# Scattering token rows in waited pairs, with four row buffers in the first layer

## The chip, the cores and the metric

The kernel runs on one core of a Trainium2 chip. The metric is the device time of one execution in microseconds (us). All times below come from the timed runs or from one profiled execution of the kernel before.

## The reference

Input is a batch of 16 images, 128 channels by 32 by 32 pixels, in float32. Two layers follow each other. Cut to what matters here:

```python
x = x + conv_moe(ln_c(x))            # layer 0: 4 expert 3x3 convs, top 2 per image, group norm, silu
t = to_tokens(x)                     # 16384 tokens of 128 channels
t = t + ffn_top2(ln_t(t))            # 8 experts of 341, top 2 per token, gated
x = from_tokens(t)
x = x + dynamic_depthwise_conv(ln_c(x))      # layer 1: 9 taps per image and channel
t = to_tokens(x)
t = t + ffn_top1(ln_t(t))            # 8 experts of 512, top 1 per token, with a capacity
return from_tokens(t)
```

Both feed-forward networks are mixtures of experts: a token's normalised row must be brought beside the other rows of its expert. The kernel does that through memory.

## The kernel before

The program has five stages, one after the other, with all engines running their own instruction streams and meeting at semaphores.

- **Stage A**, about 106 to 804 us: the first layer's convolutions, one image per pass of a software pipeline, and the routing of its tokens. 16 images.
- **Stage B**, 804 to 1308 us: the first expert network, 72 tiles of 512 rows.
- **Stage C**, 1308 to 1803 us: the second layer's convolution and its routing, again one image per pass.
- **Stage D**, 1803 to 2083 us: the second expert network, 40 tiles of 512 rows.
- **Stage F**: the sum and the output.

In stages A and C each image has 1024 tokens, 8 for each of the 128 partitions. Its routing works like this. ACT writes the normalised rows into a row buffer (`route_rows` in stage A, `c_rows` in stage C). PE turns them (`route_turn`) and computes the gate's logits (`logits`). DVE picks the experts and works out a slot for every row (`route_choose`, `route_second`, `route_place`; in stage C `choose` and `place_rows`), writes the slots into `slot_i` and raises `slots_known`. POOL's `scatters` then issues indirect DMAs that write the rows to `slot_rows` in memory, 128 rows each. Stage A has two choices per token and so 16 scatters per image (a copy of the rows with another id goes to the second choice); stage C has one choice and 8 scatters.

A row buffer can be written again only when its scatters have landed. Stage A has one buffer for each choice: `row_buffer` gives `k`, so the buffers of image b are those of image b-1. Stage C has one choice and gives `i.u`, the parity of the image.

```python
rows = [tA([TPI, ROW]) for _ in range(2)]
def row_buffer(p, i, k):
    return k if p == "A_" else i.u
```

The order on POOL matters. In stage A's pass for image i, POOL scatters image i-2 (L600), then adds the convolved shared part of image i+1 (`acc0`, L635). In stage C's pass it adds two sets of expert rows into the tokens of image i+2 (`sum_rows`, L646 and L649), scatters image i-2 (L600), and copies the borders of image i+1 (L663 to L668). POOL takes its instructions strictly in this order. In stage C, DVE's pass begins with `choose(i-2)`, then waits for `sum_rows(i+2)`, computes moments (L1817, L1822), adds the turned convolution (L1921), and, woven with other work, places the rows of image i-2; its last instruction before the scatters is L1898. PE's pass of image i+1 waits for the borders.

SP loads the images in stage A (a load of 512 KB each, after `acc0` of two images before), and in `tile_loads` writes fill rows behind each expert's last row, waits until all scatters have landed, and loads tiles of rows. The weights of the second expert network, `wd1_h`, `wd1_l`, `wd2_h` and `wd2_l`, are prepared in the setup and lie untouched until stage D.

Of the kernel before, what the change touches and what calls it, by code (L numbers as in the profile page):

```python
# [32 lines left out]
F32 = mybir.dt.float32  # L33
# [129 lines left out]
def build(nc, a, out):  # L163
    slots = nc.dram_tensor("slot_rows", (SLOTS, ROW), F32, kind="Internal").ap()
    back0 = nc.dram_tensor("ffn0_rows", (2 * TOKENS, C), F32, kind="Internal").ap()
    parked = nc.dram_tensor("conv1_weights", (P, (1 + TAPS) * P), F32, kind="Internal").ap()
    back1 = nc.dram_tensor("ffn1_rows", (TOKENS, C), F32, kind="Internal").ap()

    ctx = ExitStack()
    with ctx:  # L170
# [15 lines left out]

        tokens = sb("tokens", [P, NT, C])
# [10 lines left out]
        wd1_h = sb("wd1_h", [P, E * HID1], F16)  # L198
        wd1_l = sb("wd1_l", [P, E * HID1], F16)
        wd2_h = sb("wd2_h", [P, E * NJ1 * C], F16)  # L200
        wd2_l = sb("wd2_l", [P, E * NJ1 * C], F16)
        work = sb("work", [P, 11800])
        small = sb("small", [P, 2860])
# [82 lines left out]
        slot_i = t([2, TPI], I32)  # L286
# [14 lines left out]

        def row_buffer(p, i, k):

            return k if p == "A_" else i.u
# [107 lines left out]
        def _(sp):  # L412
# [50 lines left out]
            for b in range(2):  # L463
                sp.dma_start(xcm[b], x_img[b]).then_inc(sem(f"x_loaded{b}"), 16)
            with sp.Fori(1, IMAGES // 2) as q:
                for u in range(2):
                    if some(q * 2 + u - 1):
                        sp.wait_ge(sem("A_acc0"), q * 2 + u - 1)
                    sp.dma_start(xcm[u], x_img[bass.ds(q * 2 + u, 1)].rearrange("b c n -> (b c) n")).then_inc(sem(f"x_loaded{u}"), 16)

            def tile_loads(p, n, before, choices):

                sp.wait_ge(sem(p + "table_ready"), 1)
                for e in range(E):
                    at_slot = sp.value_load(tail_i[0:1, e:e + 1], min_val=0, max_val=SLOTS - TILE)
                    sp.dma_start(slots[bass.ds(at_slot, TILE), :].rearrange("(q p) c -> p q c", p=P),
                                   fills).then_inc(sem(p + "tails"), 16)
                sp.wait_ge(sem(p + "tails"), 16 * E)
                sp.wait_ge(sem("zeroed"), 16 * (TOKENS // TILE + 1))
                for k in range(2):  # L480
                    sp.wait_ge(sem(f"{before}scattered_rows{k}"), 16 * NT * choices // 2)
# [21 lines left out]
            tile_loads("B_", TILES0, "A_", 2)  # L503

# [25 lines left out]
            def final(i):  # L530
                nxt = i
                if live(nxt, IMAGES):
                    if some(nxt.b - 1):
                        sp.wait_ge(sem("F_added"), nxt.b - 1)
                    src = back1[bass.ds(nxt.b * PIX, PIX), :]
                    sp.dma_start(zf[nxt.u].rearrange("p (t c) -> p t c", t=TPI),
                                 src.rearrange("(t p) c -> p t c", p=P)).then_inc(sem(f"F_loaded{nxt.u}"), 16)
# [12 lines left out]
        def _(pool_e):  # L550
# [125 lines left out]
        def _(pe):  # L676
# [38 lines left out]
            def route_turn(p, i):  # L715
                pe.wait_ge(sem(p + "rows_ready"), i.b + 1)
                turn(tp, [rows[row_buffer(p, i, 0)][:, tt, 0:C] for tt in range(TPI)]).then_inc(sem(p + "nT_done"), 1)
# [125 lines left out]
            def counts(p):  # L843

                pe.wait_ge(sem(p + "msum"), IMAGES)
                pe.matmul(sm_a[:, 32:32 + E], ones, msum16, start=True, stop=True).then_inc(sem(p + "counts_done"), 1)

            def ffn(p, n, nj, gated, w1, w3, w2):
# [49 lines left out]
                pe.wait_ge(sem(p + "table_ready"), 1)  # L898
# [79 lines left out]
            counts("C_")  # L978
            ffn("D_", TILES1, NJ1, False, (wd1_h, wd1_l), None, (wd2_h, wd2_l))
# [13 lines left out]
        def _(act):  # L993
# [20 lines left out]
            def route_rows(p, i):  # L1014
# [8 lines left out]
                normalise(p, i, lambda tt: rows[buf][:, tt, 0:C], tok, row_stats, "rows_ready")  # L1023
# [20 lines left out]
            def a_step(i):  # L1044
# [161 lines left out]
        def _(dve):  # L1206
# [223 lines left out]
            def route_place(p, i, choices):  # L1430
# [3 lines left out]
                bufs = [rows[row_buffer(p, i, k)] for k in range(choices)]  # L1434
                for k, buf in enumerate(bufs):
                    dve.tensor_scalar(buf[:, :, C], idf, float(k * TOKENS), None, ALU.add)
                    if isinstance(i.b, int) and i.b < 3 - choices:
# [63 lines left out]
                first = 0 if choices == 2 else i.u  # L1501
# [159 lines left out]
            def table(p, src, limit):  # L1661

                dve.wait_ge(sem(src + "counts_done"), 1)
# [37 lines left out]
                dve.tensor_scalar(tab_i[one, 1, :], o1, float(E - 1), None, ALU.min).then_inc(sem(p + "table_ready"), 1)  # L1701
# [244 lines left out]
            def f_step(i):  # L1946
# [3 lines left out]
                dve.wait_ge(sem(f"F_loaded{i.u}"), i.h * 16 + 16)  # L1950
# [41 lines left out]
```

## Time and profile before

| | |
|---|---|
| time, median of 3 runs | 2196.42 us (2194.99 to 2196.72) |
| the profiled execution's own time | 2197.74 us |
| its span | 2195.9 us |
| PE busy | 1691.0 us, 77% |
| DVE busy | 1490.3 us, 68% |
| POOL busy | 1051.3 us, 48% |
| ACT busy | 1013.4 us, 46% |

The share of an engine over the whole span mixes five stages. None of the engines is full, and in stages A and C the engines hand work around in a circle, once per image. So the thing to look for is the period of a pass, and which engine's wait ends last in it.

### The profile page before, as it was taken

The page shows a single profiled execution, that of the slowest core. Times are in us where ns is not written, and L with a number is a line of the kernel's source. Part 1 is how long each engine was busy: PE and PEld are TensorE (multiplying, and loading weights), DVE is VectorE, ACT ScalarE, POOL GpSimd, SP SyncE. Part 2 cuts the span into 40 slices and gives each one's busy share as a digit, 9 for nine tenths or more (in the row PEclk, how much of TensorE's full clock was granted, in tenths as well). Part 3 has the DMA queues.
Part 4 walks back from the last instruction along what each step waited for, and adds up shares of the span by engine and source line. Part 5 has one row for each costly group of instructions (what it writes and reads, how often), then busy time and mean ns, then how long its engine had stood idle before and what let it go on. Part 6 is the DMA issues. An engine that isn't in the chain of part 4 may idle for free.

```text
span 2195.9 us, 40156 instructions
## 1 busy us (share of the span) xinstructions
PE 1691.0 (77%) x8918; PEld 928.4 (42%) x8919; DVE 1490.3 (68%) x5369; ACT 1013.4 (46%) x1718; POOL 1051.3 (48%) x1196
## 2 busy tenths in 40 slices
PE   0378888888889539999999965777777829999722
PEld 0334444444444215555555533444444414444322
DVE  1856776777777437777777757655555438888688
ACT  0434434434344327777777742444444415555411
POOL 1001535445354536777777763344444435666600
PEclk9879999999999759999999987999999959999955
DMA  9400111111110132222222223122220032222044
GB/s 269 129 11 24 47 40 42 43 39 44 41 43 27 46 95 68 78 77 78 75 78 78 74 57 86 49 59 59 59 59 20 22 81 67 80 69 80 21 154 152
DMA packets 180084, 149.20 MB, mean 68 GB/s; under 512 B 19303, under 2 KB 161823, under 8 KB 179961
## 3 DMA queue, kind: packets, MB, share of 16 engines
q1 hardware_dynamic: 153336, 98.05, 15.8%
q0 software_dynamic: 26624, 49.93, 6.8%
q14 instruction: 98, 0.79, 0.1%
q8 instruction: 26, 0.43, 0.1%
HBM read 76.00 MB, written 77.34 MB: 70 GB/s over the span
## 4 chain that ended last, share of the span: by engine, by line
PE 44%; DVE 21%; issue 13%; POOL 9%; ACT 6%; DMA 3%; SPq 2%; ACTq 1%; DVEq 1%; POOLq 0%
PE banks L711 11%; PE banks L713 11%; PE banks L712 11%; PE banks L706 7%; POOL slot_rows L600 6%; ACT work L1011 3%; SPq L419 2%; DVE small L1817 2%; DMA slot_rows<-work,small 1%; ACT work L1104 1%; PE banks L724 1%; POOL tokens L646 1%; POOL tokens L649 1%; DVE small L1330 1%; DVE small L1215 1%
## 5 line engine op out<-in xcount | busy, mean ns | idle before, releaser
L600 POOL DMA_INDIRECT slot_rows<-work,small x384 | 392.0, 1021 | 456.5 <-DVE small L1898 180.7
L621 POOL DMA_INDIRECT ffn_rows<-work x448 | 482.7, 1077 | 255.6 <-issue 184.6
L706 PE MATMUL banks<-small,work 128*128 128x128 f32 x1920 | 291.5, 301 | 327.5 <-ACT work L1011 140.0
L706 PEld LDWEIGHTS banks<-small,work 128*128 128x128 f32 x1920 | 245.0, 155 | 409.5 <-issue 248.0
L1708 DVE TENSOR_TENSOR work<-work 128x512 f16<-128x512 f32 x376 | 261.3, 695 | 12.6
L711 PE MATMUL banks<-work,wb_h 128*128 128x512 f16 x648 | 246.7, 381 | 2.2 <-DVE work L1741 2.2
L712 PE MATMUL banks<-work,wb_h 128*128 128x512 f16 x648 | 246.6, 381 | 0.0
L713 PE MATMUL banks<-work,wb_l 128*128 128x512 f16 x648 | 246.6, 381 | 0.0
L711 PE MATMUL banks<-work,wa_h 128*128 128x512 f16 x576 | 230.6, 400 | 3.6 <-ACT work L1042 3.3
L1724 DVE SCALAR_TENSOR_TENSOR work<-banks,small,work 128x512 f32<-128x512 f32 x216 | 161.6, 748 | 101.3 <-ACT work L1118 101.3
L713 PE MATMUL banks<-work,wa_l 128*128 128x512 f16 x576 | 229.6, 399 | 0.0
L712 PE MATMUL banks<-work,wa_h 128*128 128x512 f16 x576 | 229.3, 398 | 0.0
L1011 ACT ACTIVATE work<-tokens,small 128x128 f32 (+1 forms) x384 | 152.7, 481 | 155.1 <-DVE small L1834 101.3
L1118 ACT ACTIVATE work<-banks,small 128x512 f32<-128x512 f32 x216 | 148.5, 687 | 91.0 <-PE banks L713 88.9
L1140 ACT ACTIVATE work<-work 128x512 f16<-128x512 f32 x216 | 134.7, 623 | 49.0 <-DVE work L1724 49.0
L1042 ACT ACTIVATE work<-banks,small 128x1024 f32<-128x1024 f32 x48 | 57.6, 1201 | 169.5 <-DVE small L1549 169.3
L914 PE MATMUL banks<-work,wb_h 128*128 128x512 f16 x432 | 112.0, 402 | 21.5 <-POOL work L668 19.9
L914 PE MATMUL banks<-work,wb_l 128*128 128x512 f16 x432 | 111.8, 401 | 21.8 <-POOL work L668 17.0
L1817 DVE BATCH_NORM_STATS2 small<-tokens 128x6 f32 (+1 forms) x256 | 53.2, 279 | 103.8 <-POOL tokens L649 100.6
L711 PE MATMUL banks<-work,wd_h 128*128 128x512 f16 x320 | 122.0, 381 | 1.9 <-DVE work L1741 1.9
L712 PE MATMUL banks<-work,wd_h 128*128 128x512 f16 x320 | 121.9, 381 | 0.0
L713 PE MATMUL banks<-work,wd_l 128*128 128x512 f16 x320 | 121.8, 381 | 0.0
(274 smaller groups left out, 2901.9 us busy)
## 6 DMA issues: line engine op xcount, KB each, us to landing
work<-slot_rows SPq DMA_DIRECT2D x112, 264.0 KB, 2.8
work<-ffn_rows SPq DMA_DIRECT2D x48, 512.0 KB, 4.8
ffn_rows<-small SPq DMA_DIRECT2D x32, 256.0 KB, 3.8
work<-in_x SPq DMA_DIRECT2D x16, 512.0 KB, 3.3
out_image<-work SPq DMA_DIRECT2D x16, 512.0 KB, 2.6
ffn_rows<-work POOLq DMA_INDIRECT x448, 2.2
slot_rows<-work,small POOLq DMA_INDIRECT x384, 2.3
slot_rows<-small SPq DMA_DIRECT2D x17, 264.0 KB, 3.5
```

The lines of the kernel that those rows point to most:

```text
L600: pool_e.indirect_dma_start(slots, bass.IndirectOffsetOnAxis(ap=slot_i[:, row_buffer(p, i, k), tt:tt + 1], axis=0), rows[row_buffer(p, i, ...
L621: pool_e.indirect_dma_start(dst, bass.IndirectOffsetOnAxis(ap=idg[old.v][:, qq, 0:1].bitcast(I32), axis=0), yt[old.u][:, qq, :], None, bou ...
L706: last = pe.transpose(dst[:, tt * P:(tt + 1) * P], x, ident)
L711: pe.matmul(dst, wh, nh, start=start, stop=False)
L712: pe.matmul(dst, wh, nl, start=False, stop=False)
L713: return pe.matmul(dst, wl, nh, start=False, stop=stop)
L914: last = pe.matmul(pair[i.u][:, half * 512:(half + 1) * 512], diag[i.u][:, w, k, :], vpad[i.u][:, v, h0 + dy:h0 + dy + H // 2, dx:dx + W], ...
L1011: last = act.activation(dst(tt), src(tt), ACT.Identity, scale=s.rstd[:, tt:tt + 1], bias=s.bias[:, tt:tt + 1])
L1118: act.activation(sg[m], psum[:, 2 + 2 * m, :], ACT.Silu, scale=scale[:, S1:S1 + 1]).then_inc(sem(p + "silu"), 1)
L1140: act.activation(gh[i.u][:, j, :], g32[j], ACT.Copy).then_inc(sem(p + "gh_done"), 1)
L1708: dve.tensor_tensor(gl[i.u][:, j, :], g32[j], gh[i.u][:, j, :], ALU.subtract).then_inc(sem(p + "gl_done"), 1)
L1724: dve.scalar_tensor_tensor(out=g32[j], in0=psum[:, 3 + 2 * m, :], scalar=scale[:, NS + S1:NS + S1 + 1], in1=sg[m], op0=ALU.mult, op1=ALU.m ...
```

## The change

Three things are done together.

1. `scatters` is issued in pairs. Before the third scatter of an image, and before every second one from there, POOL waits until all scatters issued so far for this image and choice have landed. Between the two choices of stage A it waits for all 8 of the first choice. That is 7 waits per image in stage A and 3 in stage C.
2. Stage A gets four row buffers, two for each parity of the image, and a semaphore for each. ACT then waits for the scatters of image b-2 in place of those of image b-1. `slot_i` gets four columns of slots for the same reason. The buffers lie over the weights of the second expert network, in a tensor `late` that holds all four weight arrays.
3. SP stores `late` (128 partitions of 32 KB, 4.19 MB) to memory behind the first two image loads, and loads it back behind the last tile load of stage B. ACT's first row write of stage A waits for the store, PE's stage D for the load.

Some semaphores are shared between the stages; their waits are for the same events as before.

```diff
         def row_buffer(p, i, k):
-            return k if p == "A_" else i.u
+            return rows_a[i.u][k] if p == "A_" else rows[i.u]
+        def row_lane(p, i, k):
+            return f"{k}{i.u}" if p == "A_" else f"{i.u}"
...
+            sp.dma_start(parked_late, late[:, :]).then_inc(sem("late_parked"), 16)
             with sp.Fori(1, IMAGES // 2) as q:
...
             tile_loads("B_", TILES0, "A_", 2)
+            sp.dma_start(late[:, :], parked_late).then_inc(sem("late_parked"), 16)
...
                 for k in range(choices):
                     for tt in range(TPI):
+                        if tt % 2 == 0 and tt + k:
+                            lane, done = (row_lane(p, i, k), tt) if tt else (row_lane(p, i, k - 1), TPI)
+                            pool_e.wait_ge(sem(f"{p}scattered_rows{lane}"), i.h * (16 * TPI) + 16 * done)
+                            apart(pool_e)
                         pool_e.indirect_dma_start(
-                            slots, bass.IndirectOffsetOnAxis(ap=slot_i[:, row_buffer(p, i, k), tt:tt + 1], axis=0),
-                            rows[row_buffer(p, i, k)][:, tt, :], None, bounds_check=SLOTS - 1, oob_is_err=False
-                        ).then_inc(sem(f"{p}scattered_rows{row_buffer(p, i, k)}"), 16)
+                            slots, bass.IndirectOffsetOnAxis(ap=slot_i[:, 2 * i.u + k if choices == 2 else i.u, tt:tt + 1], axis=0),
+                            row_buffer(p, i, k)[:, tt, :], None, bounds_check=SLOTS - 1, oob_is_err=False
+                        ).then_inc(sem(f"{p}scattered_rows{row_lane(p, i, k)}"), 16)
...
+            pe.wait_ge(sem("late_parked"), 32)
             ffn("D_", TILES1, NJ1, False, (wd1_h, wd1_l), None, (wd2_h, wd2_l))
...
-                earlier = i.b if p == "A_" else i.h
-                if some(earlier):
-                    act.wait_ge(sem(f"{p}scattered_rows{buf}"), earlier * (16 * TPI))
+                if isinstance(i.b, int) and i.b == 0 and p == "A_":
+                    act.wait_ge(sem("late_parked"), 16)
+                    apart(act)
+                if some(i.h):
+                    act.wait_ge(sem(f"{p}scattered_rows{row_lane(p, i, 0)}"), i.h * (16 * TPI))
...
-                    if some(old.b):
-                        act.wait_ge(sem("A_scattered_rows1"), old.b * (16 * TPI))
-                    act.activation(rows[1][:, :, 0:C], rows[0][:, :, 0:C], ACT.Copy).then_inc(sem("A_rows2_ready"), 1)
+                    if some(old.h):
+                        act.wait_ge(sem(f"A_scattered_rows1{old.u}"), old.h * (16 * TPI))
+                    act.activation(rows_a[old.u][1][:, :, 0:C], rows_a[old.u][0][:, :, 0:C], ACT.Copy).then_inc(sem("A_rows2_ready"), 1)
```

## Rows read from the trace of the kernel before

**Rows 1.** Busy time by stretch; columns are named in the first line.

```profile
core 0: us, PE busy (x) PEld busy (x) DVE busy (x) ACT busy (x) POOL busy (x), PEclk, DMA share, GB/s
291.00:643.00 352.00, 310.39 (x1630) 159.68 (x1629) 252.65 (x1531) 151.25 (x262) 171.54 (x154) 0.96 0.12 42
1402.00:1674.00 272.00, 207.52 (x1232) 129.35 (x1232) 155.50 (x900) 125.90 (x240) 135.50 (x140) 0.94 0.19 55
```

**Rows 2.** POOL's timeline in stage A: start, duration, and the idle time before it.

```profile
214.40 1.78 POOL L600 DMA_INDIRECT slot_rows<-work,small  x1 [10.80 <-issue]
...
330.52 1.72 POOL L600 DMA_INDIRECT slot_rows<-work,small  x1 [10.22 <-DVE small L1502]
...
356.28 2.35 POOL L635 TENSOR_TENSOR work<-work 128x1024 f32<-128x1024 f32 x1 [4.70 <-ACT work L1042]
...
497.15 0.97 POOL L600 DMA_INDIRECT slot_rows<-work,small  x1 [0.30 <-issue]
498.43 0.97 POOL L600 DMA_INDIRECT slot_rows<-work,small  x1 [0.30 <-issue]
...
642.97 1.71 POOL L600 DMA_INDIRECT slot_rows<-work,small  x1 [8.56 <-DVE small L1502]
...
717.01 1.79 POOL L600 DMA_INDIRECT slot_rows<-work,small  x1 [6.91 <-DVE small L1502]
```

**Rows 3.** Who waited for whom in stage A, 200 to 800 us: total, times, longest.

```profile
POOL slot_rows L600 <- DVE small L1502: 152.3, 15, 12.7
...
PE banks L706 <- ACT work L1011: 58.6, 25, 13.7
ACT work L1011 <- DMA slot_rows<-work,small: 47.9, 12, 9.3
```

**Rows 4.** The chain in stage A, and at its end: start, length, what.

```profile
497.15 2.31 DMA slot_rows<-work,small
...
801.92 2.30 DMA slot_rows<-work,small
```

**Rows 5.** All 384 scatters of the run: first and last start, landing.

```profile
L600 POOL DMA_INDIRECT slot_rows<-work,small x384: 969/972/1958, 214.4 to 1791.1; - x192
...
DMA to landing us min/median/max: 2.2/2.3/4.4
```

**Rows 6.** POOL's timeline in stage C, one pass.

```profile
1469.65 2.35 POOL L649 TENSOR_TENSOR tokens<-tokens,work 128x1024 f32 x1 [0.18 <-POOL tokens L646]
1482.96 1.02 POOL L600 DMA_INDIRECT slot_rows<-work,small  x1 [10.96 <-DVE small L1898]
...
1493.01 0.26 POOL L663 COPY work<-work 128x64 f16<-128x64 f16 x1
...
1494.22 2.34 POOL L646 TENSOR_TENSOR tokens<-tokens,work 128x1024 f32 x1
```

**Rows 7.** The chain in the same pass, where DVE hands over to POOL.

```profile
1481.95 0.13 DVE small L1898
...
1482.96 0.34 POOL slot_rows L600
```

**Rows 8.** POOL's timeline: the first of the 8 scatters of images 0, 12, 14 and 15 in stage C.

```profile
1401.98 1.01 POOL L600 DMA_INDIRECT slot_rows<-work,small  x1 [22.79 <-DVE small L1898]
...
1726.67 0.99 POOL L600 DMA_INDIRECT slot_rows<-work,small  x1 [13.47 <-DVE small L1898]
...
1767.53 0.97 POOL L600 DMA_INDIRECT slot_rows<-work,small  x1 [8.24 <-DVE small L1898]
...
1781.74 0.97 POOL L600 DMA_INDIRECT slot_rows<-work,small  x1 [2.30 <-DVE small L1898]
```

**Rows 9.** The chain at the end of stage C.

```profile
1796.29 3.13 DMA slot_rows<-small
```

**Rows 10.** PE's timeline in stage C, before and behind the borders.

```profile
1494.60 1.62 PE L914 MATMUL banks<-work,wb_l 128*128 128x512 f16 x6 [2.87 <-POOL work L668]
...
1503.29 1.07 PE L706 MATMUL banks<-small,work 128*128 128x128 f32 x8 [1.81 <-DVE tokens L1921]
```

**Rows 11.** SP's issues around the two new transfers, and DMA issues by line with us to landing.

```profile
1241.17 27.21 SPq L491 DMA_DIRECT2D work<-slot_rows  x5
```

```profile
work<-in_x SPq DMA_DIRECT2D x16, 512.0 KB, 3.3
```

More of the change, by code:

```diff
@@ L197, in build @@
         wb2_l = sb("wb2_l", [P, E * NJ0 * C], F16)
[L198 to L201, printed above, removed]
+        late = sb("late", [P, 4 * E * HID1 // 2])
+        wd1_h, wd1_l, wd2_h, wd2_l = (late[:, k * (E * HID1 // 2):(k + 1) * (E * HID1 // 2)].bitcast(F16) for k in range(4))
         work = sb("work", [P, 11800])
-        small = sb("small", [P, 2860])
+        small = sb("small", [P, 2876])
         def carve(tensor):
@@ L285, in build @@
         idf = t([TPI])
-        slot_i = t([2, TPI], I32)
+        slot_i = t([4, TPI], I32)
         hg = t([1])
@@ L300, in build @@
         shared_end = P * TPI + 2 * TPI * ROW
+        tL = carve(late)
+        rows_a = [[tL([TPI, ROW]) for _ in range(2)] for _ in range(2)]
         def row_buffer(p, i, k):
-            return k if p == "A_" else i.u
+            return rows_a[i.u][k] if p == "A_" else rows[i.u]
+        def row_lane(p, i, k):
+            return f"{k}{i.u}" if p == "A_" else f"{i.u}"
         xcm = [tA([PIX]) for _ in range(2)]
@@ L476, in tile_loads @@
                     sp.dma_start(slots[bass.ds(at_slot, TILE), :].rearrange("(q p) c -> p q c", p=P),
-                                   fills).then_inc(sem(p + "tails"), 16)
-                sp.wait_ge(sem(p + "tails"), 16 * E)
+                                   fills).then_inc(sem("tails"), 16)
+                sp.wait_ge(sem("tails"), 16 * E if p == "B_" else 32 * E)
                 sp.wait_ge(sem("zeroed"), 16 * (TOKENS // TILE + 1))
-                for k in range(2):
-                    sp.wait_ge(sem(f"{before}scattered_rows{k}"), 16 * NT * choices // 2)
+                if choices == 2:
+                    for lane in ("00", "01", "10", "11"):
+                        sp.wait_ge(sem(f"A_scattered_rows{lane}"), 16 * NT // 2)
+                else:
+                    for lane in ("0", "1"):
+                        sp.wait_ge(sem(f"C_scattered_rows{lane}"), 16 * NT // 2)
                 def load_tile(i):
@@ L716, in route_turn @@
                 pe.wait_ge(sem(p + "rows_ready"), i.b + 1)
-                turn(tp, [rows[row_buffer(p, i, 0)][:, tt, 0:C] for tt in range(TPI)]).then_inc(sem(p + "nT_done"), 1)
+                turn(tp, [row_buffer(p, i, 0)[:, tt, 0:C] for tt in range(TPI)]).then_inc(sem(p + "nT_done"), 1)
             def logits(p, i, w):
@@ L845, in counts @@
                 pe.wait_ge(sem(p + "msum"), IMAGES)
-                pe.matmul(sm_a[:, 32:32 + E], ones, msum16, start=True, stop=True).then_inc(sem(p + "counts_done"), 1)
+                pe.matmul(sm_a[:, 32:32 + E], ones, msum16, start=True, stop=True).then_inc(sem("counts_done"), 1)
             def ffn(p, n, nj, gated, w1, w3, w2):
@@ L1433, in route_place @@
                 dve.wait_ge(sem(p + ("rows2_ready" if choices == 2 else "rows_ready")), i.b + 1)
-                bufs = [rows[row_buffer(p, i, k)] for k in range(choices)]
+                bufs = [row_buffer(p, i, k) for k in range(choices)]
                 for k, buf in enumerate(bufs):
                     dve.tensor_scalar(buf[:, :, C], idf, float(k * TOKENS), None, ALU.add)
-                    if isinstance(i.b, int) and i.b < 3 - choices:
+                    if isinstance(i.b, int) and i.b < 2:
                         dve.memset(buf[:, :, C + 2:ROW], 0.0)
@@ L1500, in route_place @@
                     dve.wait_ge(sem("dve_steps"), seen)
-                first = 0 if choices == 2 else i.u
+                first = 2 * i.u if choices == 2 else i.u
                 dve.tensor_copy(slot_i[:, first:first + choices, :], slot_f[:, 0:choices, :]).then_inc(sem(p + "slots_known"), 1)
```

17 lines of the change are left out of this document (10 added, 7 removed).

## The prediction

> **What bounds the kernel now.** I read the table of busy time by stretch first, to see which stages a change in the scatters can touch [rows 1]. In stage A's middle PE is busy for 88% of the time (310.39 of 352 us); in stage C for 76%, POOL for 50%. No engine is full, so the order of hand-overs sets the period of a pass. Then I read POOL's timeline in both stages, then the waits, then the chain of waits across one pass.
>
> Stage A: the scatters of an image begin every 39.0 us, from the first to the one of image 11 ((642.97 - 214.40) / 11) [rows 2]. A block of 16 takes 21.06 us from its first start to the time when POOL falls idle before `acc0` (356.28 - 4.70 - 330.52), `acc0` another 2.35. The rest, some 15 us, POOL idles, most of it for DVE's slots: 152.3 us in 15 waits [rows 3]. So POOL has spare time. But the buffer is tight. ACT waits for the landing of the last image's first choice before it writes rows, 47.9 us in 12 waits, and PE waits for ACT's rows, 58.6 us [rows 3]. The chain goes through that landing [rows 4]: the 8th scatter starts at 497.15 and is seen landed 2.31 us later. Scatters, landing, ACT's rows, PE's turn, DVE's choice, scatters: one circle, closed in most images through one single buffer.
>
> Stage C: the circle is another one. POOL ends its sums at 1472.0, idles 10.96 us for DVE, scatters 8 times from 1482.96 to 1493.01, goes straight into the borders and at 1494.22 straight into the next sums [rows 6]. No idle time stands between scatters, borders and sums, and DVE cannot begin its part before the sums. The two engines hand over with no slack: whatever is added inside POOL's block of scatters is added to the period. The passes repeat every 27.1 us.
>
> **The change, part by part.**
>
> *The price of one wait.* Without a wait scatters follow each other by 1.28 us (497.15 to 498.43) [rows 2]. With it, the next one starts when the one before has landed, plus what POOL takes from a semaphore to its first busy time. The landing is 2.31 us after the start of the scatter [rows 4]; over all 384 it is 2.2 / 2.3 / 4.4 [rows 5]. The wake-up I take from the hand-over by DVE: L1898 ends at 1482.08, the scatter is busy at 1482.96, so 0.88 us [rows 7]. Before the change this lead-in is hidden behind the scatter that runs; behind a wait it stands bare. One wait costs 2.31 + 0.88 - 1.28 = 1.91 us. Bounds: landing 2.2 with a lead-in of only 0.30, the idle time between queued scatters, gives 1.22; a landing of 2.9, a quarter of the way to the longest, gives 2.5. I take 1.91, since both parts are measured on this very instruction.
>
> The Trainium skill bears on this term (DMA: Bandwidth & Descriptors, section on the anatomy of a GpSimd-issued DMA): such a transfer has a fixed part of about 2.0 us, mostly the receipt of the last write, and bytes over 436 GB/s beside it. For 67.6 KB that is 2.15 us as an estimate, and a wait would cost 1.75 us in place of 1.91; the 46 waits that count below would come to about 7 us less. The row shows 2.31, and I keep it. [...]
>
> *Stage C, 3 waits per image, 5.7 us.* The blocks of images 0 to 12 are in the circle: the pass that scatters image 12 still has borders behind its scatters, for which PE's last image waits; the passes for images 13 to 15 have none. So 13 x 5.73 = 74.5 us. The end: the block of image 14 begins at 1767.53 and POOL is free at 1781.74 - 2.30 = 1779.44 [rows 8]; with 5.7 more that is 1785.2, so the last block starts 3.8 us later, and ends 9.5 us later than now. Now its last scatter starts at 1791.1 [rows 5] and lands at 1793.4, while the fill rows behind the experts land at 1799.4 [rows 9]. So 6.0 us are hidden and 3.5 show. Stage C: +78.
>
> *Stage A, 7 waits per image, 13.4 us.* A block becomes 21.06 + 13.4 = 34.4 us. Behind it stands `acc0`, 2.35, with 0.3 on either side. So POOL needs 37.4 us per image, and its 15 us of spare time are gone. Against this stands the gain: with four buffers the row write waits for a landing one image further back, that is never. The other engines' period can fall by 47.9 / 14 = 3.4 us, from 39.0 to 35.6, above PE's 34.4 us of work per image (0.88 x 39.0). So POOL, off the circle before, becomes the bound at 37.4, and most of the gain of the buffers is lost. From the first scatter on, unbroken: 16 x 34.4 + 13 x 2.95 + 0.6 = 589.4 us. 214.40 + 589.4 = 803.8, landed 1.3 us later at 805.1, where it is 801.92 + 2.30 = 804.2 now [rows 4]. That is +1. Then the image loads: each is issued when `acc0` is done and takes 3.3 us [rows 11], and POOL has now no idle time there, so it falls on the first pair of scatters. No row shows that overlap. It costs between nothing and 4.4 - 2.3 = 2.1 us for each of 13 images; I take 0.5, since a median of 2.3 says that few landings are long: +6. Stage A: +7. If the other engines did not get faster at all, image 13's block would start at 717.01 as now [rows 2], and three blocks behind each other would land at 717.01 + 3 x 34.4 + 0.6 + 1.3 = 822: +18. If everything is as ideal as it can be, it is +1. `acc0` itself comes about 13 us later; ACT's silu of the first expert, which waits for it, comes some 17 us into the next pass, and that covers it.
>
> *The weights parked.* 4.19 MB at the rate of an image load (0.52 MB in 3.3 us) [rows 11] take 26 us. The store begins behind the first two image loads, at about 107 us, and is done long before the first rows, which are written shortly before the first scatter at 214. Queued behind it on SP is only the third image's load, which waits for `acc0` anyhow. The load back is issued on SP behind the last tile load, at about 1268 [rows 11], when 40 us of stage B are left; it ends near 1295, ahead of the first row loads of stage C. PE needs the weights 500 us later. Nothing, with +12 as an upper bound should the transfer take twice as long and the row loads queue behind it. The shared semaphores, the extra clears of two buffers and the renamed waits cost nothing that a view shows.
>
> *The sum.* +7 + 78 = +85 us. On the profiled execution's own time that is 2197.7 + 85 = 2282.7; it lies 1.3 us above the median of the runs, so for the median I say 2281.
>
> **The rivals.**
>
> *The wait is cheap.* If the sequencer prepared the next scatter while it waits, a wait costs 1.22. Then stage C gives 39 x 1.22 = +48 with a hidden end, and in stage A a block is 29.6, POOL is not the bound, and the period of 35.6 saves 13 x 3.4 = 44 less the 8.5 by which the last block is longer: -36. Sum +12, 2208; with half of the gain met by the next wait in line, 2226. For it: nothing in a row. Against: the hand-over from DVE shows 0.88 with POOL long idle [rows 7].
>
> *Faster.* The same trade with the sign turned, through one cause: a landing that is short when only two scatters are in flight, so that the 2.31 are mostly queueing. The balance is 39 waits in stage C and 7 at the end of stage A against 44 us gained: it tips at 0.96 us per wait, a landing and lead-in of 2.24 together. At 0.5 it gives 23 - 44 = -21, 2175. Against: the shortest of 384 landings is 2.2 [rows 5], the first ones of each block, with nothing ahead of them, among them.
>
> *PE's clock.* In stage C PE waits 2.87 us for the borders [rows 10]; that becomes 8.6. The granted clock is 0.94 on the mean there [rows 1], and the six matmuls behind that gap take 1.62 us where others take 1.46. If all work from there to the turn at 1503.29 ran at 1.2 in place of 2.4 GHz, some 3.4 us are added, of which the wait of 1.81 us for DVE hides about half; with the turn itself slower by 0.8 that is 2.4 us in 13 passes: +31, 2312. Against: the clock is back soon after such gaps, as the means show.
>
> *Longer landings.* The landings of both stages at 2.7 and the image loads at full price: +0.4 x (112 + 42) = +62 beside +20 for the loads, up to 2360.
>
> *The change does nothing*: the waits would have to be met on arrival, for which a landing under 1.3 us is needed. Excluded by rows 5 but for errors of mine.
>
> **How the numbers follow.** Forecast as worked out 0.72, cheap wait 0.08, faster 0.03, clock 0.07, longer landings 0.08, no effect 0.02. The likeliest one's own range, by a wait of 1.8 to 2.0 and stage A between +1 and +18, is 2270 to 2297. The range given reaches to the clock's case on one side and two thirds of the way to the cheap wait on the other: 2248 to 2318. About 0.2%, 4 us, is what a measurement here can tell from no change. Faster 0.03, same 0.02, slower 0.95.
>
> **What would show it.** Pairs of scatters that start 1.28 apart, and pairs that start 4.47 apart (1.28 + 2.31 + 0.88). Stage C's passes at 32.8 us in place of 27.1, with POOL's idle time for DVE unchanged near 11. Stage A's passes at 37 to 39, with ACT's wait for the landing gone and POOL's wait for the slots nearly gone; stage A ending 1 to 18 us later. Stages B and D and the output as long as before. Wrong would be the forecast if pairs follow by under 4 us, if landings in pairs differ from 2.3, if PE in stage C shows waits of its own by a clock that stays low, or if the load of the weights is still under way when stage C asks for its first rows.

## The result, and the profile after

The changed kernel takes 2327.38 us, median of 8 runs (2323.83 to 2330.84), against 2196.36 us of the kernel before, median of 8 runs (2192.71 to 2201.76). The ratio is 1.060 with a 95% interval of [1.0585, 1.0611]. It is slower, as forecast, but by 131 us and not by 85: the time lies 9 us above the upper end of the range. The profiled execution took 2325.57 us, with a span of 2323.6 us.

The page of the changed kernel shows where to look first: in its costliest groups the scatters of stage A now wait for their own landings.

```profile
L620 POOL DMA_INDIRECT slot_rows<-late,small x256 | 261.2, 1020 | 350.7 <-DMA slot_rows<-late,small 251.3
...
ffn_weights<-late SPq DMA_DIRECT2D x1, 4096.0 KB, 14.7
```

POOL's timeline in stage A (start, duration, idle time before) answers [rows 2]. It shows the pairs: two scatters 1.27 us apart, then 2.18 us of idle time for the landing and the lead-in, and the next one 4.42 us after the one that began the pair (307.81 - 303.39). The forecast was 4.47. Not all pairs are that short: behind the first pair of a block, 68 of the 96 in stage A lie between 4.40 and 4.50, and the mean is 4.55.

```profile
290.57 2.37 POOL L655 TENSOR_TENSOR work<-work 128x1024 f32<-128x1024 f32 x1
298.17 1.77 POOL L620 DMA_INDIRECT slot_rows<-late,small  x1 [5.23 <-DVE small L1525]
300.24 0.97 POOL L620 DMA_INDIRECT slot_rows<-late,small  x1 [0.30 <-issue]
303.39 0.97 POOL L620 DMA_INDIRECT slot_rows<-late,small  x1 [2.18 <-DMA slot_rows<-late,small]
304.66 0.97 POOL L620 DMA_INDIRECT slot_rows<-late,small  x1 [0.30 <-issue]
307.81 0.97 POOL L620 DMA_INDIRECT slot_rows<-late,small  x1 [2.18 <-DMA slot_rows<-late,small]
...
332.29 2.37 POOL L655 TENSOR_TENSOR work<-work 128x1024 f32<-128x1024 f32 x1
...
665.29 1.72 POOL L620 DMA_INDIRECT slot_rows<-late,small  x1 [2.68 <-DVE small L1525]
```

The same timeline in stage C, against [rows 6] and [rows 8]: POOL's wait for DVE is 11.03 us, as before (10.96), the block of eight is longer, and the borders and sums follow straight behind it. From 1448.35 to 1777.70 lie 10 passes of 32.9 us; before it was 27.2, and 32.8 was forecast.

```profile
1448.35 1.02 POOL L620 DMA_INDIRECT slot_rows<-work,small  x1 [22.86 <-DVE small L1921]
...
1579.55 1.01 POOL L620 DMA_INDIRECT slot_rows<-work,small  x1 [11.03 <-DVE small L1921]
1581.78 0.98 POOL L620 DMA_INDIRECT slot_rows<-work,small  x1 [1.22 <-issue]
1584.97 0.97 POOL L620 DMA_INDIRECT slot_rows<-work,small  x1 [2.21 <-DMA slot_rows<-work,small]
...
1597.17 2.33 POOL L666 TENSOR_TENSOR tokens<-tokens,work 128x1024 f32 x1
...
1777.70 1.00 POOL L620 DMA_INDIRECT slot_rows<-work,small  x1 [11.03 <-DVE small L1921]
```

Busy time by stretch, against [rows 1] (the second stretch holds 10 passes, the one before held 10 of 27.2):

```profile
core 0: us, PE busy (x) PEld busy (x) DVE busy (x) ACT busy (x) POOL busy (x), PEclk, DMA share, GB/s
291.00:643.00 352.00, 289.91 (x1551) 151.37 (x1550) 261.88 (x1456) 146.41 (x255) 160.14 (x145) 0.96 0.12 40
1448.00:1777.00 329.00, 215.41 (x1229) 129.98 (x1230) 154.72 (x899) 125.91 (x240) 135.15 (x140) 0.84 0.16 46
```

In the first stretch every engine does fewer instructions than before in the same 352 us, but DVE is busy longer: 261.88 us for 1456 instructions, where it was 252.65 us for 1531. That is 0.180 us for one against 0.165, and it is the trace of what the forecast missed.

**Where the 131 us went.** The medians lie 131 us apart, the two profiled executions 128 (2325.57 and 2197.74), and their traces divide these 128. Stage A ends 45 us later: its last scatter starts at 847.18 and lands at 849.47, before at 804.22 [rows 4]. From there to the first scatter of stage C the difference grows by 1 us (1448.35 against 1401.98 is +46.4). Stage D begins 127.5 us later, by POOL's first instruction in it (1930.87 against 1803.33), so stage C costs 81. Stage D is as long as before. Forecast were +7 for stage A and +78 for stage C. Nearly the whole miss is in stage A.

**What the trace suggests for stage A.** The first scatters of images 0 to 11 lie 40.83 us apart ((665.29 - 216.17) / 11), where 37.4 was forecast and 39.0 was the old value. POOL still waits for DVE before these blocks (5.23 and 2.68 us in the rows above), so it isn't the bound there; it becomes that only from image 13 on, whose block starts 0.17 us after `acc0`. DVE's timeline shows something that was hardly there before:

```profile
290.53 2.44 DVE L1365 TENSOR_SCALAR small<-small 128x8 f32<-128x8 f32 x1
292.89 0.21 DVE L1379 TENSOR_TENSOR small<-small 128x64 f32<-128x64 f32 x1
...
331.63 3.06 DVE L1324 TENSOR_TENSOR small<-small 128x8 f32<-128x8 f32 x1
```

A DVE instruction over 8 columns takes 2.44 and 3.06 us, and ends when POOL's `acc0` ends (290.57 + 2.37 = 292.94; 332.29 + 2.37 = 334.66). Before the change the first of these instructions took 0.16 us, and where `acc0` stood DVE was idle or read PE's banks for its statistics, which `acc0` did not lengthen:

```profile
285.32 0.16 DVE L1342 TENSOR_SCALAR small<-small 128x8 f32<-128x8 f32 x1
...
319.58 0.70 DVE L1509 BATCH_NORM_STATS2 small<-banks 128x6 f32<-128x512 f32 x1 [1.77 <-PE banks L713]
```

```profile
317.95 2.35 POOL L635 TENSOR_TENSOR work<-work 128x1024 f32<-128x1024 f32 x1 [5.90 <-ACT work L1042]
```

The same holds over the whole stage. Take for each DVE instruction beside `acc0` what it took beyond the median of the same instruction in its run. Over the 14 `acc0` from 200 us to the end of the stage that sums to 0.9 us in the kernel before (single instructions lengthened by up to 0.4 us) and to 30.5 us in the changed one, where 12 of the 14 hold a DVE instruction for 2.3 to 3.1 us. Some of these DVE instructions begin up to 0.7 us ahead of `acc0`'s record, as the one of 3.06 us does, so the starts on the two engines are not exact against each other. The chain of waits of the changed kernel has no piece of POOL or a DMA from 216 to 660 us, and both stops shown above stand in it: DVE is on the chain there.

So the theory after the result was: the scatters' waits push `acc0` by 13 us, out of DVE's idle time and into DVE's chain of small steps, which sets the period of stage A; DVE stands still for as long as `acc0` runs. The rivals: that something waits for the late `acc0` itself, POOL's longer list alone (block, `acc0`, image load), longer landings, or the row buffers in the other memory place.

### The profile page after: what moved, and what is told of

It is laid out like the page before. It is cut to its first block, busy times and chain, and to the rows that moved or that the text cites. A ratio compares the mean times of both kernels' runs of the same rounds, so it can differ in the third digit from the quotient of the medians.

```text
span 2323.6 us, 40362 instructions
## 1 busy us (share of the span) xinstructions
PE 1695.0 (73%) x8918; PEld 930.2 (40%) x8919; DVE 1519.9 (65%) x5369; ACT 1013.7 (44%) x1718; POOL 1045.3 (45%) x1196
## 4 chain that ended last, share of the span: by engine, by line
PE 40%; DVE 22%; issue 13%; DMA 9%; POOL 7%; ACT 5%; SPq 2%; ACTq 1%; DVEq 1%; POOLq 0%
PE banks L731 10%; PE banks L732 10%; PE banks L733 10%; PE banks L726 7%; DMA slot_rows<-work,small 5%; POOL slot_rows L620 4%; DMA slot_rows<-late,small 3%; ACT work L1032 2%; SPq L429 2%; DVE small L1840 2%; DVE small L1353 1%; ACT work L1127 1%; POOL tokens L669 1%; POOL tokens L666 1%; DVE small L1328 1%
## 5 line engine op out<-in xcount | busy, mean ns | idle before, releaser
L726 PE MATMUL banks<-small,work 128*128 128x128 f32 x1792 | 274.8, 303 | 337.9 <-ACT work L1032 122.2
L620 POOL DMA_INDIRECT slot_rows<-late,small x256 | 261.2, 1020 | 350.7 <-DMA slot_rows<-late,small 251.3
L726 PEld LDWEIGHTS banks<-small,work 128*128 128x128 f32 x1792 | 232.2, 157 | 414.4 <-issue 236.7
L620 POOL DMA_INDIRECT slot_rows<-work,small x128 | 126.1, 985 | 305.3 <-DVE small L1921 174.3
L733 PE MATMUL banks<-work,wb_l 128*128 128x512 f16 x648 | 246.1, 380 | 0.0
L731 PE MATMUL banks<-work,wa_h 128*128 128x512 f16 x576 | 227.5, 395 | 3.5 <-ACT work L1065 3.2
L732 PE MATMUL banks<-work,wa_h 128*128 128x512 f16 x576 | 226.2, 393 | 0.0
L934 PE MATMUL banks<-work,wb_l 128*128 128x512 f16 x432 | 118.6, 420 | 57.2 <-POOL work L688 52.4
L1032 ACT ACTIVATE work<-tokens,small 128x128 f32 (+1 forms) x256 | 101.8, 481 | 105.4 <-DVE small L1857 105.4
L1764 DVE TENSOR_TENSOR work<-banks,work 128x512 f16<-128x512 f32 x112 | 76.4, 682 | 76.4 <-ACT work L1157 76.4
L731 PE MATMUL banks<-work,late 128*128 128x512 f16 x320 | 122.0, 381 | 1.6 <-DVE work L1764 1.5
## 6 DMA issues: line engine op xcount, KB each, us to landing
ffn_weights<-late SPq DMA_DIRECT2D x1, 4096.0 KB, 14.7
```

The lines of the kernel that those rows point to most:

```text
L620: pool_e.indirect_dma_start(slots, bass.IndirectOffsetOnAxis(ap=slot_i[:, 2 * i.u + k if choices == 2 else i.u, tt:tt + 1], axis=0), row_b ...
L726: last = pe.transpose(dst[:, tt * P:(tt + 1) * P], x, ident)
L731: pe.matmul(dst, wh, nh, start=start, stop=False)
L732: pe.matmul(dst, wh, nl, start=False, stop=False)
L733: return pe.matmul(dst, wl, nh, start=False, stop=stop)
L934: last = pe.matmul(pair[i.u][:, half * 512:(half + 1) * 512], diag[i.u][:, w, k, :], vpad[i.u][:, v, h0 + dy:h0 + dy + H // 2, dx:dx + W], ...
```

## The experiments

Each was timed in three rounds beside the kernel before, whose median lay between 2195.29 and 2196.83 us in these comparisons. Edits are against the changed kernel unless said otherwise. "Waits in A" and "in C" are the waits between pairs of scatters in those stages.

**1. Four buffers and parking, no waits.**

```
-                        if tt % 2 == 0 and tt + k:
+                        if False:
```

> The changed kernel without any wait between scatters, in either stage; the four buffers and the parked weights stay. By the sum of the prediction the buffers alone free 3.4 us per image in stage A: about 44 us less than the kernel before, 2155, with stage C at 27.2 us per pass as before. The rival: ACT's wait for the landing only stood in front of another wait of the same circle, so that little is gained, 2185 to 2200.

2190.3 us, ratio 0.997 [0.9957, 0.9979]: the buffers with the parking give 6.5 us, not 44. The parking itself costs nothing that shows. The first scatters of images 0 to 12 still lie 38.9 us apart ((679.8 - 213.0) / 12), where it was 39.0 ((682.1 - 214.4) / 12); what is gained comes behind image 12, where the last scatter starts at 791.8 in place of 801.9. The wait for the landing has gone from ACT's list, but the place is taken by another. ACT's timeline for the rows of one image, first this kernel, then the one before:

```profile
498.35 2.03 ACT L1032 ACTIVATE late<-tokens,small 128x128 f32 x5 [1.43 <-DVE small L1370]
```

```profile
499.57 3.19 ACT L1011 ACTIVATE work<-tokens,small 128x128 f32 x8 [2.34 <-DMA slot_rows<-work,small]
```

ACT starts its rows 1.2 us sooner, not 2.34: it waits for the row statistics too, and these were nearly as late as the landing. DVE's last instruction for them, in the kernel before:

```profile
498.19 0.17 DVE L1347 SCALAR_TENSOR_TENSOR small<-small 128x8 f32<-128x8 f32 x1
```

It ends at 498.36, the landing came at 499.46 (497.15 + 2.31 [rows 4]), 1.1 us behind it. The view of waits had written all 2.34 us on the landing because that came last. In the other images of the middle of the stage the row statistics end 0.3 to 1.8 us before ACT begins, and only in the last two images 2.9 and 3.8 us. The chain of waits of this kernel shows the circle that is left in stage A: ACT's rows, PE's turn, ACT's copy, some 10 us of DVE's statistics and small steps one behind another, ACT's silu, then the convolutions.

```profile
447.15 2.90 ACT work L1032 x8
450.09 1.11 PE banks L726 x8
451.39 1.03 ACT tokens L1080
...
458.67 0.17 DVE small L1370
458.84 1.14 DVE work L1673
...
462.94 1.21 ACT work L1065
```

From 212 to 660 us no piece of this chain is POOL's or a DMA's. Before, scatter and landing were pieces of it [rows 4]. Two circles of nearly the same length ran side by side; taking one away gave next to nothing.

**2. The waits in A alone.**

```
-                        if tt % 2 == 0 and tt + k:
+                        if choices == 2 and tt % 2 == 0 and tt + k:
```

> The waits in stage A only. If stage C costs what its trace shows (32.9 in place of 27.2 us per pass, and the end), this is 81 us below the changed kernel: 2246, which is 50 above the kernel before, all of it in stage A. If the two stages work on each other (the same queue, the same memory), it is another number.

2246.9 us, ratio 1.023 [1.0214, 1.0254], +50 over the kernel before. The stage is as in the full change (block starts 250.9, 293.6, 333.0, 375.6, the last scatter at 846.0).

**3. The waits in C alone** (the condition with `choices == 1`).

> Four buffers, the waits in stage C only. If the stages add up, this is the run without any wait plus the 81 us that stage C takes longer in the trace of the changed kernel: 2190 + 81 = 2271, between 2266 and 2276. By the price of 1.91 us alone, with 13 images in the circle and the end, 2190 + 78 = 2268. If PE's clock had a share of its own in stage C, the trace shows stretches there in which another wait than POOL's ends last, and the time is above 2276.

2271.4 us, ratio 1.035 [1.0328, 1.0363]: 81 us over the kernel without waits. 131 us is, within 1 us, what the three parts add up to: -6.5 for the buffers, +56.6 for the waits in A, +81.1 for those in C. That it is so near is partly luck: the kernel before stood at 2196.8 beside experiments 1 and 2 and at 2195.3 beside this one.

**4. Waits in A, with `acc0` where DVE is idle.** `acc0` is issued in the middle of POOL's block, between the 12th and the 13th scatter, near the time that it had before.

```
+                        if between and (k, tt) == (1, 4):
+                            between()
...
-                scatters("A_", i + (-2), 2)
+                scatters("A_", i + (-2), 2, acc0 if both else None)
```

> As the run with waits in stage A only, and POOL issues acc0 whole, behind the 12th of the 16 scatters of a pass in place of behind the 16th. POOL's work is the same. Theory 1: acc0 falls beside DVE's idle time again, the long instruction vanishes, and the time falls by 20 to 40 us, with POOL's block and acc0 at 37.2 us as the new bound. Theory 2, the lateness: also faster, but with the long instruction where it was. If neither: the same time or, should POOL wait for the silu in the middle of its block, some 5 to 20 us more.

2220.6 us, ratio 1.011 [1.0091, 1.0129]: 26 us less than experiment 2 by the place of one instruction. The period is back at 38.9 us ((681.28 - 214.53) / 12). POOL does the same work, with the same waits, in the same buffers. Its waits for landings in the stage sum to 253.2 us in experiment 2 and to 251.1 us here, so longer landings are out, and so is the place of the buffers, which is the same in experiment 1 with its 38.9 us. POOL and DVE around `acc0`:

```profile
319.40 2.34 POOL L656 TENSOR_TENSOR work<-work 128x1024 f32<-128x1024 f32 x1 [1.61 <-DMA slot_rows<-late,small]
```

```profile
320.11 1.65 DVE L1549 SCALAR_TENSOR_TENSOR small<-small 128x1 f32<-128x1 f32 x1
322.23 0.16 DVE L1561 COPY small<-banks 128x2 f32<-128x2 f32 x1 [0.47 <-PE banks L778]
```

Two statistics instructions beside this `acc0` take their usual 0.68 and 0.21 us. The one behind them still stands until `acc0` ends, at 321.76 against 321.74, though it is over a single column; but it has idle time behind it. Over the 14 `acc0` DVE's instructions beside them took 6.1 us more than usual, where it was 30.9 us in experiment 2.

Is it the stop, or that `acc0` comes late? Two things wait for `acc0` in the program: ACT, before a later silu of the same image, and SP, before an image load. In the traces of experiment 2 and of the changed kernel no engine's wait is ended by one of the 14 `acc0`, nor by an image load.

**5. Waits in A, `acc0` computed twice.** The doubled dose: a second, identical `acc0` behind the first.

> As the run with waits in stage A only (2247), and POOL computes acc0 twice, one behind the other; the result is the same. Theory 1, DVE stands still while POOL's tensor_tensor runs: a second long instruction, or one of 5 us, in the middle of DVE's chain, and 1.5 to 2.5 us more per image in the middle of the stage, so 20 to 35 us more in all with POOL's longer end. Theory 2, the stall is not on the circle: POOL has 3.8 us of idle time per image that takes the 2.5 us, so that only the last three or four images get longer, up to 8 us.

The time decides nothing: the four runs lie far apart (2237.5 to 2280.9 us, median 2275.2), one of them even below experiment 2's 2246.9, and there is no interval. The trace can be read. It is of an execution of 2270.5 us, where that of experiment 2 took 2246.2. The period is 43.0 us ((556.06 - 211.91) / 8), 2.2 us more than in experiment 2. There are now two stalls, one for each:

```profile
286.95 2.36 POOL L655 TENSOR_TENSOR work<-work 128x1024 f32<-128x1024 f32 x1
289.49 2.39 POOL L658 TENSOR_TENSOR work<-work 128x1024 f32<-128x1024 f32 x1 [0.18 <-POOL work L655]
```

```profile
286.78 2.57 DVE L1368 TENSOR_SCALAR small<-small 128x8 f32<-128x8 f32 x1
...
289.60 2.36 DVE L1386 TENSOR_TENSOR small<-small 128x64 f32<-128x64 f32 x1
```

A longer list on POOL would add time too, but it would do so by using up POOL's waits for DVE before its blocks. These are 43.1 us in 12 waits here and 45.4 in 12 in experiment 2, so POOL's list did not set the period. What DVE's instructions beside `acc0` took beyond their usual length went from 30.9 to 56.6 us.

**6. Waits in A, `acc0` in its place but short.** From the third image on it works on 8 of the 1024 columns; the rest of that sum, a part of the shared convolution's contribution, is left out.

> As the run with waits in stage A only (2247), and from the third image on acc0 takes 8 of its 1024 columns; the output leaves out the shared part of the rest, in part. POOL's order and lateness stay. If the stall of DVE is the cause of the 40.8 us period, it falls to 38 to 39, as in the run with acc0 inside the block, and the time to 2210 to 2222. If lateness were the cause, 2240.

2215.4 us, ratio 1.009 [1.0065, 1.011]: 32 us less than experiment 2. The period is 38.4 us ((672.56 - 212.13) / 12). `acc0` takes 0.22 us, as late as in experiment 2, and no DVE instruction beside it is long. POOL's list is 2.1 us shorter per image, which may explain the 5 us by which it beats experiment 4, but not the 26 us that 4 gained with a list of full length. A form with the short `acc0` from the first image on, for which 30 to 45 us less were expected, has no time.

**7. The kernel before, with the waits in A alone**: two row buffers, nothing parked.

> The kernel before with the waits in stage A and nothing else: two row buffers, nothing parked. Landing of the 8th scatter comes three waits, 5.7 us, later, and ACT writes the next image's rows only then. If the buffers are what keeps the waits bearable, the circle through the single buffer grows by at least 5.7 us in most passes on the 39.0: 2196 + 13 x 5.7 + 13 = 2283 or more. If the row write has slack enough, it is near the run with four buffers, 2247.

2329.5 us, ratio 1.061 [1.059, 1.0625], +134 over the kernel before and 83 more than the same waits with four buffers. The waits of 200 to 900 us: who waited for what, in total, times, longest.

```profile
POOL slot_rows L604 <- DMA slot_rows<-work,small: 232.5, 103, 3.3
...
ACT work L1015 <- DMA slot_rows<-work,small: 136.6, 15, 15.2
```

With two buffers the longer blocks hold up ACT's rows, and the period is 46.5 us ((769.82 - 211.44) / 12). So the four buffers are worth nearly nothing by themselves, but much once the blocks are longer.

**8. One wait per image in C** (before the fifth scatter), none in A.

```
-                        if tt % 2 == 0 and tt + k:
+                        if choices == 1 and tt == 4:
```

> No waits but one per image in stage C, in the middle of the 8 scatters. By the price of 1.91 us per wait in 13 passes of the circle, and a hidden end, this is 25 us more than the run without waits: 2190 + 25 = 2215. If a wait's cost were not linear (PE's clock, the drained queue), the first wait costs clearly more or less than a third of the 81 us that three cost, that is not between 22 and 30.

2213.7 us, ratio 1.0075 [1.0058, 1.0092]: +23 over experiment 1, where three waits gave +81. The end of the stage hides one wait and not three, so the pass is the better measure: 29.1 us here, 27.3 in experiment 1 and 32.9 with three waits, which is 1.8 us for one wait and 5.7 us for three. The price is about the same for each wait.

**9. The whole change, with `acc0` inside the block** as in experiment 4.

> The changed kernel whole, waits in both stages, with acc0 behind the 12th scatter. If the two stages add up as before, it is the changed kernel less the 26 us that the same edit gave with waits in stage A only: 2327 - 26 = 2301. If not, 2310 to 2327.

2301.9 us, ratio 1.048 [1.0463, 1.0498]: 26 us less than the changed kernel, as in stage A alone. The stall is in the changed kernel what it is in the reduced ones.

**10. No waits, and stage C's scatters one pass later.** If the hand-over between POOL and DVE is what sets the pass in stage C, scatters that are one image further behind need not wait for DVE's last step. POOL scatters image i-3 after the sums of image i+2.

```
-                scatters("C_", i + (-2), 1)
+                scatters("C_", i + (-3), 1)
```

> The run without any wait, and in stage C POOL scatters image i-3 in place of i-2 in pass i, so the 8 scatters run while DVE does its part, and not behind it. If POOL's scatters are wholly in stage C's circle, as the prediction of 5.7 us per pass needs, the period falls from 27.2 by about their 10 us down to what bounds next (PE works 20.5 us per pass, POOL's own list 16.5): 21 to 23 us, some 13 x 5 = 65 us less, 2125. If the circle has another leg of the same length, little is gained, 2180 to 2190.

2186.2 us, ratio 0.996 [0.9949, 0.9971], 4 us below experiment 1, whose interval overlaps this one. The pass is still 27.26 us ((1662.61 - 1417.28) / 9). The sums now stand beside DVE's chain, and it is the stall again, in another stage and with other instructions:

```profile
1498.87 2.35 POOL L666 TENSOR_TENSOR tokens<-tokens,work 128x1024 f32 x1
1501.39 2.34 POOL L669 TENSOR_TENSOR tokens<-tokens,work 128x1024 f32 x1 [0.18 <-POOL tokens L666]
```

```profile
1498.91 2.38 DVE L1911 TENSOR_TENSOR small<-small 128x64 f32<-128x64 f32 x1
...
1501.41 2.36 DVE L1330 TENSOR_TENSOR small<-small 128x16 f32<-128x16 f32 x1
```

For the same 900 instructions DVE is busy 201 us in ten passes, where it was 155.50 [rows 1]. The chain of this run goes round through PE, ACT and DVE, and both stopped instructions stand in it. But DVE is not most of it: from 1404 to 1674 us 28% of the chain is PE's L940.

**11. The same, with the scatters ahead of the sums.**

> The run with the scatters one pass later (2186, stage C still 27.3 us per pass) has POOL's two sums beside DVE's chain, and its trace shows two of DVE's small instructions there at 2.4 us each. Here POOL scatters first and sums after, so that the sums fall into the time in which DVE waits for PE's logits. If the stall by POOL's tensor_tensor is what ate the gain, the two long instructions go and the pass falls by 2.5 to 4.7 us: 2125 to 2155. If the stall is hidden and another leg holds the circle, 2180 to 2190.

2178.8 us, ratio 0.993 [0.9909, 0.9942], the fastest version of all, and 17 us faster than the kernel before; 2125 to 2155 was expected. The long DVE instructions are gone (160.01 us busy for 900 instructions), but the pass is 26.9 us ((1673.52 - 1404.24) / 10), 0.3 us less. So the stop was a piece of experiment 10's circle, and taking it away uncovered another of nearly the same length. POOL's timeline shows its pieces:

```profile
1501.58 1.01 POOL L620 DMA_INDIRECT slot_rows<-work,small  x1 [1.80 <-DVE small L1927]
...
1512.47 2.37 POOL L666 TENSOR_TENSOR tokens<-tokens,work 128x1024 f32 x1
1515.01 2.34 POOL L669 TENSOR_TENSOR tokens<-tokens,work 128x1024 f32 x1 [0.18 <-POOL tokens L666]
1526.00 0.30 POOL L683 COPY work<-work 128x64 f16<-128x64 f16 x1 [8.64 <-DVE work L1957]
```

The sums stand behind the eight scatters, DVE's next part stands behind the sums, and the borders and the next scatters stand behind that. POOL's list alone isn't the bound, since POOL waits for DVE twice per pass (8.64 and 1.80 us). The chain runs through POOL's scatters and sums, DVE's moments, PE's turn, ACT's copy and DVE's choice, back to the scatters.

## Why the forecast held in part, and where it failed

**The price of one wait: right.** 1.91 us was forecast as landing plus lead-in less the pitch of queued scatters. Most pairs follow by 4.42 to 4.44 us where 4.47 was forecast, so a wait costs 1.88 (4.43 less twice 1.275), and 2.0 in the mean of stage A (4.55). The chain at the end of stage A has its pieces: from landing to the next busy scatter 0.87 us, and 2.28 us of landing.

```profile
842.75 2.28 DMA slot_rows<-late,small
...
845.91 0.97 POOL slot_rows L620
846.88 0.30 issue
847.18 2.29 DMA slot_rows<-late,small
```

**Stage C: right, +81 against +78.** The step "whatever is added inside POOL's block of scatters is added to the period" holds: +5.73 per pass, in 10 passes (32.94 against 27.20), and experiment 8 shows that it is linear. The 3 us too few are in the end. From the first scatter of image 13 to that of image 15 the stage grew by 5.9 us (38.3 against 32.4) where 3.8 was forecast. And the last block, which runs beside the stores of the fill rows, took 16.5 us from its first start to its last where it had taken 9.4, so +7.2 and not +5.7: of its landings that were waited for, two took 3.50 and 3.13 us:

```profile
1909.47 3.50 DMA slot_rows<-work,small
...
1915.12 3.13 DMA slot_rows<-work,small
```

**PE's clock: the rival was half right, and it cost nothing.** The granted clock in stage C fell from 0.94 to 0.84 on the mean, with PE's idle times of 9 us before the borders, and six matmuls behind one such gap took 2.74 us where they had taken 1.62 [rows 10]:

```profile
1597.56 2.74 PE L934 MATMUL banks<-work,wb_h 128*128 128x512 f16 x6 [9.24 <-POOL work L688]
```

But the pass grew by what the waits cost and by nothing else. PE is not on the circle there: POOL's sums and DVE's part behind them are.

**The parking: right, nothing.** The store of 4 MB landed in 14.7 us, not 26, and experiment 1 has it in a kernel that is faster than the one before. The first scatter came at 216.2 us in the profiled execution of the changed kernel and between 211.5 and 215.5 in those of the variants that park too, so that shift isn't the parking's.

**Stage A: wrong, +45 in the trace against +7.** Two steps failed.

The first is "`acc0` itself comes about 13 us later ... and that covers it". I asked who waits for `acc0`, and nobody did. I didn't ask what runs beside it, so that its new place went into the sum at nothing. A DVE instruction beside it took 2.3 to 3.1 us in 12 of 14 images, in the chain that sets stage A's period, and experiments 4 and 9 give the price: 26 us by time. By the trace, experiment 4's last landing is at 826.8, against 849.5 in the changed kernel: 22.7 of the 45 us. The Trainium skill has this as a rule (SBUF — State Buffer, section on who interferes with whom): DVE and GpSimd share one pair of ports, a DVE instruction with two inputs in SBUF contends with a GpSimd instruction that reads there, and in the modes that use both ports, which a `tensor_scalar` can enter, the one that comes first holds the pair while the other stands still. The trace agrees on who contends: a two-input `tensor_tensor` went from 0.17 to 3.06 us and a `tensor_scalar` from 0.16 to 2.44, each until POOL's instruction had ended, while statistics with one input kept their length. It doesn't show the order: by the records the stopped DVE instruction often began first, by 0.04 us and 0.66 us in these two. That the shared ports are the reason is the page's; the runs here show the stop and its length.

The second is "the other engines' period can fall by 47.9 / 14 = 3.4 us, from 39.0 to 35.6". It hardly fell: 38.9 us in experiment 1, with waits for landings gone and POOL with spare time. The 47.9 us were a wait for two semaphores, written on the later one; the other came only 1.1 us before it where I looked, and 0.3 to 1.8 us before ACT's start in the middle of the stage. That gain was meant to pay for the waits in A. Without it POOL's 37.4 us (a block with `acc0` in it took 35.8 to 39.6 us) fit inside 38.9 and cost next to nothing in the middle of the stage, which experiment 4 shows. They cost at the end, where PE has less to do (in experiment 1 it is busy for 28 of the 56 us from 716 to 772, against 313 of 352 in the middle) and the other engines' period falls to some 28 us (experiment 1's last blocks start at 715.8, 744.4 and 772.2), but POOL's does not (718.7, 756.5 and 792.2 in experiment 4). By the last block that is 20 us, and the last block is 12.7 us longer (824.5 - 792.2 against 791.8 - 772.2): 33 us in the trace, 30 by time. Against the kernel before, whose last scatter comes 10 us later than experiment 1's, 23 of them show. The forecast had this case as "if the other engines did not get faster at all", with a landing at 822; experiment 4 lands at 826.8. It stood in the range of stage A, and the stall stood nowhere, so both together lay outside.

**The rival "faster" by short landings** is out: no landing in pairs was under 2.2 us. "Cheap wait" is out by the pitch of 4.43, where it needs 3.8. "Longer landings" too, but for the last block: the changed kernel's landings are 2.2, 2.3 and 3.6 us (least, median, longest), where the longest had been 4.4 [rows 5].

**What is open.** Which DVE instructions are stopped was seen only where they met a POOL instruction: two-input ones, `tensor_scalar` and once a cast, on float32 in SBUF. Never stretched were `BATCH_NORM_STATS2`, whether it reads the banks or `tokens` in SBUF, and `BATCH_NORM_AGGREGATE`, but no run was made for it. How much of experiment 6's gain is POOL's shorter list wasn't separated. Why experiment 5 had runs 40 us apart isn't known. And for experiment 11 the trace shows a circle through POOL's scatters and sums and DVE's part as the next bound, but no run took it away.

## What to carry to other kernels

When a wait is added to a queue, look at everything behind it that is shifted, and ask of each not only who needs its result, but which engine's busy time it will now stand beside. A wait that a view puts down to one releaser is an upper bound on what its removal gives; look up when the other semaphores of the same wait came, and whether a second circle of the same length runs beside it. Work that fits into a stage's period in its middle can still cost at its end, where the other engines have less to do.

## What was unexpected about the hardware

A DVE instruction of 0.16 us over 8 columns, and one over a single column, took up to 3.09 us when it met a 2.35 us `tensor_tensor` of POOL on 128x1024 float32, and ended with it. Not every DVE instruction does. In the traces of this case 101 `BATCH_NORM_STATS2` that read 128 columns of `tokens` in SBUF began while such a POOL instruction ran, and took 0.27 to 0.30 us as they always do. In 352 us of stage A the stops put DVE's mean per instruction from 0.165 to 0.180 us, and it cost the kernel 26 us. With two such POOL instructions in a row there were two stops. DVE's timeline for another image shows the longest of those quoted:

```profile
413.84 3.09 DVE L1328 SCALAR_TENSOR_TENSOR small<-small 128x8 f32<-128x8 f32 x1
```

An indirect scatter on POOL started 1.27 us after the one before it when nothing was waited for, and 0.87 us after a landing when that was waited for. Its landing took 2.2 us at the least and 2.3 in the median with two in flight, no less than in blocks of eight or sixteen [rows 5].
